# Layer-norm statistics of two row tiles at a time on GpSimd, and a new order of the first layer's steps

### What does this kernel compute?

```python
h = relu(layernorm(x))                      # rows of 512, eps 1e-5
q, k, v = h @ Wq + bq, h @ Wk + bk, h @ Wv + bv
adj = zeros(N, N); adj[src, dst] = 1
a = (q @ k.T / sqrt(512)) * adj + (1 - adj) * -1e6
x = x + softmax(a) @ v
h = relu(layernorm(x))
agg = segment_sum(h[src], dst) / max(segment_sum(1, dst), 1)
x = x + alpha * (agg @ W.T + b)
```

### What does the change do?

GpSimd's steps take tiles in pairs: one negative mean and one chain of variance, power and product for tiles t and t+1, each operation two columns wide, each waiting for both tiles' sums or squares. The second layer still takes one tile at a time. The four lists of steps are written anew; no step of the other three engines is added or dropped.

```diff
-PE_ORDER = ("Mk0 Mk1 c3 bb M0 c2 M1 c3 T0 T1 M2 c2 T2 M3 T3 c2 G0 G1 G2 G3 c2 V0 V1 c1 V2 c3 V3 V4 V5 c3 V6 c3 G4 c2 G5 "
-            "c2 G6 V7 c2 G7 c3")
-ACT_ORDER = ("sum0 sq0 sum1 sum2 k0 sum3 sq1 sq2 k1 rows0 rows1 sum4 k2 M0 T0 sq3 T1 rows2 M1 M2 rows3 T2 sum5 k3 M3 T3 "
-             "sq4 sum6 sq5 wv0 sum7 sq6 rows4 wv1 G0 sq7 G1 k4 G2 k5 rows5 rows6 T4 k6 G3 rows7 V0 T5 V1 T6 V2 k7 k8 V3 V4 "
-             "T7 k9 k10 V5 k11 k12 V6 G4 G5 G6 V7 k13 G7 k14 k15")
-DVE_ORDER = ("o8 bb o3 T0 T1 o1 M0 M1 M2 M3 T2 T3 gsum o1 usum turn4 o1 wv0 G0 wv1 G1 o1 G2 o1 turn5 o1 turn6 o1 dot0 G3 "
-             "dot1 V0 dot2 o1 V1 turn7 T4 T5 o1 dot3 o1 V2 T6 dot4 o3 V3 T7 o2 V4 dot5 o2 V5 dot6 V6 o1 G4 o3 dot7 o1 G5 "
-             "G6 V7 G7")
-POOL_ORDER = ("sum0 sq0 sum1 sum2 sq1 sum3 sum4 sq2 sq3 sq4 sum5 sum6 sum7 sq5 sq6 sq7")
+PE_ORDER = ("Mk0 Mk1 bb c2 M0 c1 M1 c1 T0 c1 M2 c2 T1 M3 T2 c2 T3 c2 G0 G1 G2 c2 G3 V0 V1 c2 V2 V3 c1 V4 c2 V5 c2 V6 c2 G4 "
+            "c2 G5 c2 G6 c2 V7 c2 G7 c3")
+ACT_ORDER = ("sum0 sum1 sq0 sum2 sq1 sum3 M0 k0 rows0 rows1 sq2 sum4 k1 M1 sq3 M2 T0 rows2 T1 k2 sum5 rows3 M3 k3 T2 T3 wv0 "
+             "wv1 sq4 sq5 sum6 sum7 rows4 k4 rows5 G0 G1 k5 sq6 G2 G3 sq7 rows6 V0 V1 rows7 T4 T5 V2 k6 V3 T6 V4 k7 k8 T7 k9 "
+             "V5 V6 k10 G4 G5 k11 G6 k12 V7 k13 k14 G7 k15")
+DVE_ORDER = ("o4 bb o2 M0 o2 M1 o1 T0 o1 T1 o1 M2 M3 T2 T3 o2 wv0 gsum usum turn4 G0 wv1 G1 G2 G3 turn5 o2 dot0 dot1 V0 o1 "
+             "T4 turn6 o2 dot2 turn7 dot3 V1 dot4 T5 V2 o2 T6 V3 o2 T7 V4 o2 dot5 o1 dot6 o1 V5 o2 V6 o2 G4 G5 o1 G6 dot7 o2 "
+             "V7 G7")
+POOL_ORDER = ("mean0 norm0 mean1 norm1 mean2 norm2 mean3 norm3")
 TURNED = 4
 WARM = 6
...
         bn = small("bn", [P, NT, 6], F32)
         mv = small("mv", [P, NT, 2], F32)
         xsum, xsq, nmean = (small(n, [P, NT], F32) for n in ("xsum", "xsq", "nmean"))
-        nhalf = small("nhalf", [P, 1], F32)
+        nhalf = small("nhalf", [P, 2], F32)
         diag_d = small("diag_d", [P, P], BF16)
         var_e, rstd, nmr = (small(n, [P, 2, NT], F32) for n in ("var_e", "rstd", "nmr"))
         negmax, rowsum, rinv = (small(n, [P, NT], F32) for n in ("negmax", "rowsum", "rinv"))
...
             nc.gpsimd.tensor_copy(iotaG0[:, :, :], iotaG0[:, :, :].bitcast(I32)).then_inc(consts, 1)
             def minus_mean(t):
-                pool.wait_ge(summed, t + 1 )
-                nc.gpsimd.tensor_scalar(nmean[:, t:t + 1], xsum[:, t:t + 1], -1.0 / D, None, ALU.mult).then_inc(centred, 1)
-
-            def inverse_deviation(layer, t):
-                link(nc.gpsimd.tensor_tensor(rstd[:, layer, t:t + 1], var_e[:, layer, t:t + 1], nhalf[:, :], ALU.pow))
+                pool.wait_ge(summed, t + 2)
+                nc.gpsimd.tensor_scalar(nmean[:, t:t + 2], xsum[:, t:t + 2], -1.0 / D, None, ALU.mult).then_inc(centred, 2)
             def norm0(t):
-                pool.wait_ge(squared, t + 1 )
-                link(nc.gpsimd.tensor_scalar(var_e[:, 0, t:t + 1], xsq[:, t:t + 1], 1.0 / D, EPS, ALU.mult, ALU.add))
-                inverse_deviation(0, t)
-                nc.gpsimd.tensor_tensor(nmr[:, 0, t:t + 1], nmean[:, t:t + 1], rstd[:, 0, t:t + 1], ALU.mult).then_inc(normed, 1)
+                pool.wait_ge(squared, t + 2)
+                two = slice(t, t + 2)
+                link(nc.gpsimd.tensor_scalar(var_e[:, 0, two], xsq[:, two], 1.0 / D, EPS, ALU.mult, ALU.add))
+                link(nc.gpsimd.tensor_tensor(rstd[:, 0, two], var_e[:, 0, two], nhalf[:, :], ALU.pow))
+                nc.gpsimd.tensor_tensor(nmr[:, 0, two], nmean[:, two], rstd[:, 0, two], ALU.mult).then_inc(normed, 2)
             def norm1(layer, t):
                 pool.wait_ge(stats, t + 1)
                 link(nc.gpsimd.tensor_scalar(var_e[:, layer, t:t + 1], mv[:, t, 1:2], EPS, None, ALU.add))
-                inverse_deviation(layer, t)
+                link(nc.gpsimd.tensor_tensor(rstd[:, layer, t:t + 1], var_e[:, layer, t:t + 1], nhalf[:, 0:1], ALU.pow))
                 nc.gpsimd.tensor_scalar(nmr[:, layer, t:t + 1], mv[:, t, 0:1], rstd[:, layer, t:t + 1], -1.0,
                                         ALU.mult, ALU.mult).then_inc(normed, 1)
...
             link(nc.gpsimd.tensor_scalar(bqk_s[:, :, :], bqk[:, :, :], SCALE, None, ALU.mult))
             nc.gpsimd.tensor_tensor(bprod[:, 0:KD], bqk_s[:, 0, :], bqk[:, 1, :], ALU.mult).then_inc(vec_ready, 1)
             for step, n in POOL_STEPS:
-                if step == "sum":
-                    minus_mean(n)
-                elif step == "sq":
-                    norm0(n)
+                if step == "mean":
+                    minus_mean(2 * n)
+                elif step == "norm":
+                    norm0(2 * n)
             def fill(i):
```

### What does the profiler show before the change?

How to read it: one execution, slowest core, us unless ns; L and a number is a source line. 1 busy time by engine, 2 the same in 40 slices (tenths; PEclk the granted TensorE clock), 3 DMA queues, 4 the chain that set the end, 5 groups by cost and what they waited for, 6 DMA issues and landing times.

```text
span 226.2 us, 3206 instructions
## 1 busy us (share of the span) xinstructions
PE 221.9 (98%) x1210; PEld 179.3 (79%) x1210; DVE 175.1 (77%) x286; ACT 81.6 (36%) x143; POOL 78.3 (35%) x106
## 2 busy tenths in 40 slices
PE   8999999999999999999999999999999999999995
PEld 5466687888888888888888888888888888888884
DVE  5899999999999794779799999999565772172223
ACT  3478987351521531221444262433241402250000
POOL 4177248100000019981107483661761515000000
PEclk9999999999999999999999999999999999999999
DMA  6899400424300002063635325253304000002222
GB/s 200 291 395 397 162 3 0 135 57 131 98 0 3 0 3 95 8 178 100 178 124 158 93 96 143 72 158 93 96 0 185 0 0 3 3 0 80 105 96 93
DMA packets 15794, 22.80 MB, mean 101 GB/s; under 512 B 2081, under 2 KB 9249, under 8 KB 15649
## 3 DMA queue, kind: packets, MB, share of 16 engines
q1 hardware_dynamic: 14912, 22.16, 30.5%
q10 hardware_dynamic: 864, 0.40, 0.6%
HBM read 15.22 MB, written 7.34 MB: 100 GB/s over the span
## 4 chain that ended last, share of the span: by engine, by line
PE 87%; POOL 4%; ACT 3%; DMA 3%; SPq 1%; issue 1%; DVE 0%; DVEq 0%
PE bank L898 20%; PE bank L889 16%; PE bank L887 16%; PE bank L888 16%; PE bank L1055 13%; PE bank L914 6%; DMA xs<-in_x 3%; POOL rstd L407 1%; ACT h L482 1%; POOL nmr L414 1%; POOL nmean L404 1%; ACT h L499 1%; ACT h L502 1%; POOL var_e L412 1%; ACT M_hi L528 0%
## 5 line engine op out<-in xcount | busy, mean ns | idle before, releaser
L619 DVE TENSOR_TENSOR ohW<-iotaW,key_b 128x1280 bf16<-128x1280 bf16 (+4 forms) x33 | 25.2, 763 | 0.0
L887 PE MATMUL bank<-hT_hi,GT_hi 128*128 128x512 f32 x64 | 25.0, 391 | 0.0
L889 PE MATMUL bank<-hT_hi,GT_lo 128*128 128x512 f32 x64 | 24.9, 389 | 0.0
L887 PE MATMUL bank<-V_hi,pT_hi 128*128 128x512 f32 x64 | 24.9, 389 | 0.0
L889 PE MATMUL bank<-V_hi,pT_lo 128*128 128x512 f32 x64 | 24.9, 389 | 0.0
L888 PE MATMUL bank<-V_lo,pT_hi 128*128 128x512 f32 x64 | 24.9, 389 | 0.0
L1055 PE MATMUL bank<-A,h_hi 128*128 128x512 f32 x64 | 24.9, 389 | 0.0
L888 PE MATMUL bank<-hT_lo,GT_hi 128*128 128x512 f32 x64 | 24.9, 389 | 0.0
L1055 PE MATMUL bank<-A,h_lo 128*128 128x512 f32 x64 | 24.9, 389 | 0.0
L914 PEld LDWEIGHTS bank<-ohW,ohL 128*128 128x128 bf16 x334 | 18.5, 99 | 5.4 <-issue 3.9
L615 DVE TENSOR_TENSOR ohL<-iotaL,lo_b 128x1024 bf16<-128x1024 bf16 x33 | 22.6, 684 | 0.1
(11 more groups left out here) (135 smaller groups left out, 487.2 us busy)
## 6 DMA issues: line engine op xcount, KB each, us to landing
turned_dram<-turned SPq DMA_DIRECT2D x32, 128.0 KB, 2.3
pT_f<-turned_dram SPq DMA_DIRECT2D x8, 512.0 KB, 3.3
xs<-in_x SPq DMA_DIRECT2D x4, 512.0 KB, 8.7
out_dram<-o_sb SPq DMA_DIRECT2D x7, 256.0 KB, 2.0
wv_raw<-in_wv SPq DMA_DIRECT2D x1, 1024.0 KB, 11.8
wk_rows<-in_wk SPq DMA_DIRECT2D x1, 1024.0 KB, 13.2
wq_rows<-in_wq SPq DMA_DIRECT2D x1, 1024.0 KB, 11.6
rows_dram<-rows_tn SPq DMA_DIRECT2D x16, 64.0 KB, 2.3
```

Source lines behind the costliest of these rows:

```text
L619: nc.vector.tensor_tensor(ohW[:, q % RING, :, 0:row].rearrange("p b (m two) -> p b m two", two=2), bcast(iotaW[:, 0:row].rearrange("p (m t ...
L887: mm(out, lhs[0][a], rhs[0][b], start=(first and k == 0), stop=False)
L889: last = mm(out, lhs[1][a], rhs[0][b], start=False, stop=(final and k == len(pairs) - 1))
```

### How long did it take before?

| | |
|---|---|
| median of 3 runs | 227.42 us (227.07 to 227.64) |
| profiled execution, span | 226.2 us |
| TensorE busy | 221.9 us (98%) |
| VectorE busy | 175.1 us (77%) |
| ScalarE busy | 81.6 us (36%) |
| GpSimd busy | 78.3 us (35%) |
| first G product starts | 28.43 us |
| first score product starts | 84.75 us |

### What was predicted before the run?

TensorE was taken as the bound where the change acts. The kernel before, 227.4 us, plus 0.6 for the later G with one batch fewer counted and 0.1 for VectorE gave 228.1 us, range 226.8 to 229.2.

### What happened to the run time?

Run time stayed within half a per cent, up by 0.40%.

The changed kernel takes 228.24 us (median of 20 runs, 227.45 to 229.57), the kernel before in the same rounds 227.44 us (20 runs, 226.83 to 228.03). The ratio is 1.0040, 95% interval 1.0026 to 1.0053: 0.8 us slower. The profiled execution took 228.88 us, with a span of 227.1 us.

The account below looks back on a forecast made before the run.

Parts of the forecast that it names:

- TensorE is the bound: From the first products' end at 11.45 us to the first G at 28.43, TensorE has about 16 us work in 17.0.
- about 1 us can be won in the stretch before the first G: Between first products and first G, TensorE's waits show only 0.17 and 0.38 us, so at most about 1 us is winnable.
- The first pair costs nothing: Tiles 0 and 1 on GpSimd: squares done at 14.5, chain ends 16.7, tile 0 normalised at 17.5 us, transpose at 17.6.
- The second pair costs 0.45 us at tile 2: Tiles 2 and 3: third square ends near 21.2, chain 23.3, tile 2 ready 24.1, TensorE wants it at 23.7 us: +0.45.
- Tile 3 comes about 0.7 us late: Before the first G: tile 3 about 0.7 late, G waits 0.4 for the last copy, starting near 28.5 us.
- VectorE waits about 1 us more early and adds 0.1 us: VectorE, early: about 1 us of waits for ring slots and M1; 0 to 1 us more, partly hidden, counted +0.1.
- The strongest way to the other side: Pairs halve GpSimd's work, tiles come before TensorE asks, most waits go: 226.6 us; faster by over 0.3% given 0.20.

### Why was the prediction right in its time, and where it was not?

The main cause of the loss of 0.8 us: in the new order TensorE is held by two chains of work that are late by nearly the same amount, so that taking away one alone gives little. Both are in the change, the first through the pairs and the second through the order. The first is the joint wait. GpSimd starts the chain for row tiles 2 and 3 when tile 3's square is there, at 21.01 us, though tile 2's was there at 18.65; TensorE then stands 0.92 and 0.43 us before their transposes, against 0.17 us before a transpose and 0.38 us before counts in the kernel before. The second is VectorE. With GpSimd back on single tiles in the new order the waits for tiles were gone and the first G product started 1.4 us earlier, yet the time fell only from a ratio of 1.0040 (1.0026 to 1.0053) to 1.0022 (1.0010 to 1.0034), since TensorE then stood for VectorE's low parts of G and of the value weights. With 1.6 us of VectorE's work left out as well it fell to 0.9993 (0.9980 to 1.0007), which is level with the kernel before, itself run with all of that work. With that work left out but the pairs kept it was 1.0026 (1.0015 to 1.0038), so that the pairs cost 0.7 us once VectorE is out of the way.

Point by point:

- Forecast: TensorE is the bound, and about 1 us can be won in the stretch before the first G. Measured: TensorE as the bound held, but the times show no such gain: with both waits gone the ratio was 0.9993 (0.9980 to 1.0007). The traces put what can be won between 0.3 and 1.1 us. The old order took 16.98 us there with twelve batches of counts, 16.4 us with eleven. The new order with single tiles took 15.80 us, and 15.30 us in an execution without waits for late weights. But the interval is shorter where its start came late: by the clock of the execution those two started the first G at 27.30 and 27.57 us, against 28.43 - 0.58 = 27.85 us. The waits of the second pair, and the late first G, used up all of it.
- Forecast: The first pair costs nothing; tile 0 is normalised at 17.5 us, ahead of its transpose at 17.6. Measured: nearly so. Tile 0 was ready at 17.24 us, earlier than forecast, but TensorE came for it earlier still: its weight load waited 0.25 us and started at 17.29.
- Forecast: The second pair costs 0.45 us at tile 2, ready at 24.1 where TensorE wants it at 23.7. Measured: the right mechanism at half its size. The wait was 0.92 us. The forecast of tile 3's square was good (21.2 us against 20.9). It assumed that a chain takes 2.1 us for one tile or for two; on two it took 2.52 us (21.01 to 23.53 us), and tile 2 was ready at 24.38 us. The rest of the miss is TensorE, which was through with the work ahead at 23.51 us and not 23.7. The length of a chain is not a constant: single ones took from 1.09 to 2.41 us in the kernel before, and the chain of two took 1.34 us in the kernel with pairs and the old order, where VectorE did other work beside it (the last section has the rows).
- Forecast: Tile 3 comes about 0.7 us late, and the first G waits 0.4 us. Measured: tile 3's transpose waited 0.43 us, and the first G about 0.3 us. That the sum comes out is in part luck, as the errors cancel: the first G was forecast near 28.5 us and started at 28.71, with the one batch less that costs 0.58 us behind it (forecast 0.57).
- Forecast: VectorE waits about 1 us more early and adds 0.1 us. Measured: it waited 1.58 us against 0.34, and in the profiled execution nothing was added behind the first G. But this step is where the prediction saw least. It took VectorE's place for a small term, while VectorE stood directly behind the chain: with the chain's delay gone, the new order still took 0.5 us more than the kernel before (227.96 against 227.52 us).
- Forecast: The strongest way to the other side: tiles come in time, and the time is 226.6 us. Measured: the single tiles gave the tiles in time, and the time was 227.96 us, as TensorE then waited for VectorE. Even with VectorE relieved it was 227.56 us, not 226.6: the gain in the stretch was taken too large.

Three things stay open. Moving tile 3's square ahead of a sum, a copy of counts and a copy of the weights' product (M1) took the waits for tiles away and won nothing (1.0054, 1.0036 to 1.0071, against 1.0040): TensorE then waited for VectorE's low part of G, which came at the same 39.52 us as before the move. That fits the second limit, but this kernel was not run with VectorE relieved. The kernel before was not run with VectorE's work left out, so no run says whether the new order would then be ahead of the old one; TensorE's products show no wait behind the first G there. And the price of the joint wait against that of the wider operations is not sharp: single operations that wait for both squares gave 1.0045 (1.0025 to 1.0065), pairs 1.0040 (1.0026 to 1.0053), free single ones 1.0022 (1.0010 to 1.0034).

A word on the single profiles: the executions differ by when their first loads land (VectorE's first one-hot starts at 8.38 us in the changed kernel's, at 8.89 us before, at 9.30 us with single tiles), and a profiled execution can be over half a microsecond off its kernel's median (228.88 against 228.24 us for the changed one). The waits say what holds an engine; the ratios say what it costs.

### What carries over to other kernels?

Joining two small operations on an idle engine saves that engine work that nobody waits for, and makes the first result wait for the second input: put the later input directly in front of the join, or leave the operations apart where the first result is wanted at once. When one wait before a full engine is taken away, look which engine has no pause left behind it; here VectorE's list, with no gap from 25.6 to 85 us, took back half of what the first repair gave (0.69 of 1.41 us in the profiled executions). A new order has to be judged with both limits in view, since a step brought forward for one engine is one put back for another.

### What did the runs show of the hardware?

A GpSimd operation on two columns is hardly dearer than on one: the power took 0.55 us on one column and 0.71 us on two at the least, variance and product 0.19 to 0.20 us on either. At other times the same operations took much longer, the power up to 1.77 us and the variance up to 3.55 us.

The work that VectorE does beside them goes with it. The chain of two for tiles 2 and 3 took 1.34 us in the kernel with pairs and the old order, beside VectorE's low parts of turned tiles, which have one input in PSUM:

```profile
24.18 0.19 POOL L410 TENSOR_SCALAR var_e<-xsq 128x2 f32<-128x2 f32 x1 [5.58 <-ACT h L500]
24.46 0.72 POOL L411 TENSOR_TENSOR rstd<-var_e,nhalf 128x2 f32<-128x2 f32 x1
25.32 0.20 POOL L412 TENSOR_TENSOR nmr<-nmean,rstd 128x2 f32<-128x2 f32 x1
...
24.23 1.28 DVE L682 TENSOR_TENSOR hT_lo<-bank,hT_hi 128x512 fp32r<-128x512 f32 x2
```

In the changed kernel it took 2.52 us (21.01 to 23.53), with one-hots beside it, whose two inputs are both in SBUF:

```profile
20.86 0.68 DVE L613 TENSOR_TENSOR ohL<-iotaL,lo_b 128x1024 bf16<-128x1024 bf16 x1
21.46 0.82 DVE L617 TENSOR_TENSOR ohW<-iotaW,key_b 128x1280 bf16<-128x1280 bf16 x1
...
22.80 0.68 DVE L613 TENSOR_TENSOR ohL<-iotaL,lo_b 128x1024 bf16<-128x1024 bf16 x1
```

The difference, 1.2 us, is more than TensorE's whole wait for tile 2 (0.92 us). By this estimate from two traces that wait needs both, a chain that starts late, at the joint wait, and one that is drawn out. No run changed VectorE's work at this place, so its share is not shown.

The longest case is in the kernel with single tiles, a variance of one column:

```profile
29.88 3.55 POOL L412 TENSOR_SCALAR var_e<-xsq 128x1 f32<-128x1 f32 x1 [5.17 <-ACT h L502]
```

and VectorE's timeline under it, back to back, until a short read of an accumulator at 33.31 us:

```profile
29.48 0.82 DVE L619 TENSOR_TENSOR ohW<-iotaW,key_b 128x1280 bf16<-128x1280 bf16 x1
30.22 0.68 DVE L615 TENSOR_TENSOR ohL<-iotaL,lo_b 128x1024 bf16<-128x1024 bf16 x1
30.83 0.81 DVE L619 TENSOR_TENSOR ohW<-iotaW,key_b 128x1280 bf16<-128x1280 bf16 x1
31.56 1.21 DVE L668 TENSOR_TENSOR wv_lo<-wv_raw,wv_hi 128x1024 fp32r<-128x1024 f32 x1
32.70 0.68 DVE L653 CUSTOM_DVE_ANT_0 g_scr<-wk_rows,bq_row 128x512 f32<-128x512 f32 x1
33.31 0.07 DVE L653 DVE_READ_ACCUMULATOR2_ANT g<- 128x1 f32 x1
```

GpSimd's operation was through just behind that read, after five of VectorE's with two inputs each. The same step took 3.55 us again with VectorE's dot products cut, and, on two columns, 3.17 us with tile 3's square moved. Those were on tiles 4 and 5, which nobody wanted at once. The Trainium skill, page "SBUF — State Buffer", section "Who interferes with whom", says that a VectorE instruction with two inputs in SBUF contends with a GpSimd one that reads SBUF, and that the port pair they share is an exclusive lock. The direction agrees with the 3.55 us and with the 1.34 against 2.52 us. In the long case the size is that of five instructions and not of one, but that is not the rule: in the changed kernel's chain the variance was through at 21.60 us and the product at 23.53 us, each just behind the end of one one-hot operation (21.54 and 23.48 us), though VectorE's next had already begun. Why GpSimd gets its turn after one operation here and after five there, these traces do not show.
